# Attention scores from float32r row tiles, two heads at a time, with a new order of work on TensorE

## What was changed

q and k are split into two float32r parts instead of three bfloat16 parts. A head then needs four products of parts, 64 rows, and two heads fill the 128 rows of the array as two row tiles, each writing banks of its own. The factor 0.25 of q goes into its weights. TensorE's order for a pair of heads becomes: transposes of the even head, the mask of an even head ahead, transposes of the odd head, the scores of both heads of the pair ahead, then PV of two steps. TensorE's attention is written out in full instead of in hardware loops.

```diff
-        q_parts = nc.dram_tensor("q_parts", [3, D, N], BF16, kind="Internal").ap()
-        k_parts = nc.dram_tensor("k_parts", [3, D, N], BF16, kind="Internal").ap()
+        q_parts = nc.dram_tensor("q_parts", [2, D, N], F32, kind="Internal").ap()
+        k_parts = nc.dram_tensor("k_parts", [2, D, N], F32, kind="Internal").ap()
...
-                for dst, src, order in ((QS[s % 2], q_parts, (0, 0, 1, 1, 0, 2)), (KS[s % 2], k_parts, (0, 1, 0, 1, 2, 0))):
+                for dst, src, order in ((QS[s % 2], q_parts, (0, 1, 0, 1)), (KS[s % 2], k_parts, (0, 1, 1, 0))):
                     for g, part in enumerate(order):
-                        pieces.append((dst[g:6 * HD:6, :, :],
-                                       src[part, c * P:(c + 1) * P, b * S:(b + 1) * S].rearrange("(h d) t -> d h t", d=HD)))
+                        rows = src[part, c * P:(c + 1) * P, b * S:(b + 1) * S].rearrange("(m r) t -> r m t", r=32)
+                        for m in range(0, 4, pairs):
+                            pieces.append((dst[g:P:4, m:m + pairs, :].bitcast(F32), rows[:, m:m + pairs, :]))
...
-            def qk_half(s, qt, j, half):
-                bank = ps[:, 2 * (j % 2) + half, :]
...
-                last = mm(bank, q, KS[s % 2][0:6 * HD, j, half * BLK:(half + 1) * BLK], start=True, stop=j % 2 == 1)
-                return last if j % 2 else mm(bank, id_bf[:], m.rearrange("p a k -> p (a k)"), start=False, stop=True)
+            def mask_even(qt):
+                for half in range(2):
+                    mm(ps[:, half, :], id_bf[:], MN[:, qt, half * BLK:(half + 1) * BLK], start=True, stop=False)
+
+            def qk_pair(s, qt, m):
+                for half in range(2):
+                    for hb in range(2):
+                        part = slice(64 * hb, 64 * hb + 64)
+                        last = mm(ps[:, 2 * hb + half, :], QS[s % 2][part, m, qt * P:(qt + 1) * P],
+                                  KS[s % 2][part, m, half * BLK:(half + 1) * BLK], start=hb == 1, stop=True)
+                        if half == 1:
+                            last.then_inc(qk_done, 1)
...
-                    if ahead:
-                        pe.wait_ge(ttr_done, HPC * i + j + 2)
-                        for half in range(2):
-                            last = qk_half(*ahead, half)
-                        last.then_inc(qk_done, 1)
-                    if j >= 4 or not first:
-                        if j % 4 == 0:
-                            pe.wait_ge(exp_done, 16 * i + 2 * j)
...
-                        if j < 4:
-                            pv(prev_s, 1, j)
-                        else:
-                            pv(s, 0, j - 4)
+                    if j % 2 == 0:
+                        if ahead:
+                            pe.wait_ge(ttr_done, HPC * i + j + 3)
+                            mask_even(ahead[1])
+                        continue
...
+                    if ahead:
+                        pe.wait_ge(ttr_done, HPC * i + j + 3)
+                        qk_pair(*ahead)
+                    if j >= 4 or not first:
+                        if j % 4 == 1:
+                            pe.wait_ge(exp_done, 16 * i + 2 * j - 2)
...
+                        for piece in (j % 4 - 1, j % 4):
+                            if j < 4:
+                                pv(prev_s, 1, piece)
+                            else:
+                                pv(s, 0, piece)
...
-            attention(pe, body, end)
+            for s in range(SEC):
+                for qt in range(QT):
+                    body(s, qt)
+            end()
...
-                go(q32[x % 2], bank, ACT.Identity, bias=bias, scale=scale)
...
-                go(parts[x % SB][:, 0, :], bank, ACT.Identity, bias=bias, scale=scale).then_inc(hi_done, 1)
-                if x >= 1:
-                    mid(x - 1)
+                go(parts[x % SB][:, 0, :], bank, ACT.Identity,
+                   bias=col("L1_cond_bk", c) if key else bq4[:, c:c + 1]).then_inc(hi_done, 1)
...
-                    tt(rest[x % 2], q32[x % 2], parts[x % SB][:, 0, :], ALU.subtract).then_inc(r1_done, 1)
-                    if x >= 1:
-                        low(x - 1)
+                    stt(parts[x % SB][:, 1, :], ps[:, r % RING, :], col("L1_cond_bk", c) if key else bq4[:, c:c + 1],
+                        parts[x % SB][:, 0, :], ALU.add, ALU.subtract).then_inc(lo_done, 1)
```

More of the change, by code:

```diff
@@ L141, in build @@
             MN = early("MN", [P, QT, S], BF16)
+            with nc.sbuf_tensor("QF", [P, 16384], F32R) as QF:
+                pass
             arena_qk = early("arena_qk", [P, 16384])
@@ L163, in build @@
         ident, ones = cst(C_ID), cst(C_ONE)
-        QS = [arena_qk[:, 8192 * k:8192 * k + 4096].bitcast(BF16).rearrange("p (h t) -> p h t", t=S) for k in range(2)]
-        KS = [arena_qk[:, 8192 * k + 4096:8192 * k + 8192].bitcast(BF16).rearrange("p (h t) -> p h t", t=S)
-              for k in range(2)]
+        QS = [QF[:, 8192 * k:8192 * k + 4096].rearrange("p (m t) -> p m t", t=S) for k in range(2)]
+        KS = [QF[:, 8192 * k + 4096:8192 * k + 8192].rearrange("p (m t) -> p m t", t=S) for k in range(2)]
         PT = arena_pt[:, :].rearrange("p (e r t) -> p e r t", e=2, r=4)
@@ L181, in build @@
         rows = carve(arena_pt, D)
-        q32 = [carve(arena_pt, 512) for _ in range(2)]
-        rest = [carve(arena_pt, 512) for _ in range(2)]
         tmp = carve(arena_pt, 512)
         ada = carve(arena_pt, 2 * DC * B).rearrange("p (c b) -> p c b", b=B)
-        parts = [SC[:, HPC - SB + k, 0:768].bitcast(BF16).rearrange("p (g t) -> p g t", t=BLK) for k in range(SB)]
+        parts = [SC[:, HPC - SB + k, :].bitcast(F32R).rearrange("p (g t) -> p g t", t=BLK) for k in range(SB)]
         ew = ctxT[0:A, 0, 0:ED * A].rearrange("p (e o) -> p e o", o=A)
@@ L277, in build @@
         xt_mm, xt_done = sem("xt_mm"), sem("xt_done")
-        proj_mm, hi_done, r1_done, mid_done, lo_done, v_done, vones = (
-            sem(n) for n in ("proj_mm", "hi_done", "r1_done", "mid_done", "lo_done", "v_done", "vones"))
+        proj_mm, hi_done, lo_done, v_done, vones, wq_scaled = (
+            sem(n) for n in ("proj_mm", "hi_done", "lo_done", "v_done", "vones", "wq_scaled"))
         qk_done, ttr_done, sub_even, sub_odd, tslot_done, exp_done = (
@@ L317, in unit_free @@
         def unit_free(eng, kind, x):
-            eng.wait_ge({"t": xt_done, "qk": hi_done, "v": v_done}[kind], x + 1)
+            eng.wait_ge({"t": xt_done, "qk": lo_done, "v": v_done}[kind], x + 1)
         block = ctx.enter_context(nc.Block())
@@ L355, in _, with section_pieces, load_pieces @@
             load(sty_w2, a["sty_w2"], ld_hyp)
-            def section_pieces(s):
+            def section_pieces(s, pairs):
                 b, c = divmod(s, DC)
                 pieces = []
-                for dst, src, order in ((QS[s % 2], q_parts, (0, 0, 1, 1, 0, 2)), (KS[s % 2], k_parts, (0, 1, 0, 1, 2, 0))):
+                for dst, src, order in ((QS[s % 2], q_parts, (0, 1, 0, 1)), (KS[s % 2], k_parts, (0, 1, 1, 0))):
                     for g, part in enumerate(order):
-                        pieces.append((dst[g:6 * HD:6, :, :],
-                                       src[part, c * P:(c + 1) * P, b * S:(b + 1) * S].rearrange("(h d) t -> d h t", d=HD)))
-                return pieces
-            def load_pieces(s, first, n):
-                for dst, src in section_pieces(s)[first:first + n]:
+                        rows = src[part, c * P:(c + 1) * P, b * S:(b + 1) * S].rearrange("(m r) t -> r m t", r=32)
+                        for m in range(0, 4, pairs):
+                            pieces.append((dst[g:P:4, m:m + pairs, :].bitcast(F32), rows[:, m:m + pairs, :]))
+                return pieces
+            def load_pieces(s, pairs, first, n):
+                for dst, src in section_pieces(s, pairs)[first:first + n]:
                     load(dst, src, ld_qk[s])
@@ L382, in _ @@
                 dst = (k_parts if key else q_parts)[:, c * P:(c + 1) * P, t0:t0 + BLK].rearrange("g p t -> p g t")
-                load(dst, parts[x % SB], st_parts[x % SB])
+                load(dst, parts[x % SB].bitcast(F32), st_parts[x % SB])
                 s, third = x // 4 - 1, x % 4 - 1
@@ L390, in _ @@
                         sp.wait_ge(xt_done, 2 * NT // 4)
-                    load_pieces(s, 4 * third, 4)
+                    load_pieces(s, 4, 3 * third, 3)
             for k in range(SB):
@@ L402, in body @@
                     bias_tile(s, qt, j)
-                    if isinstance(qt, int) and 1 <= s < SEC - 1 and 1 <= qt <= 3 and j % 2 == 0:
+                    if isinstance(qt, int) and 1 <= s < SEC - 1 and 1 <= qt <= 4 and j % 2 == 0:
                         if qt == 1 and j == 0:
                             sp.wait_ge(qk_done, s * TPS)
-                        load_pieces(s + 1, 4 * (qt - 1) + j // 2, 1)
+                        load_pieces(s + 1, 2, 4 * (qt - 1) + j // 2, 1)
```

(93 more changed lines are left out.)

## The program it belongs to

```python
x = _ln(src) * (1.0 + scale) + shift                       # (2, 1024, 256)
q = (x @ Wq + bq).reshape(B, S, N_HEAD, HEAD_DIM).transpose(0, 2, 1, 3)
k = (x @ Wk + bk).reshape(B, S, N_HEAD, HEAD_DIM).transpose(0, 2, 1, 3)
v = (x @ Wv + bv).reshape(B, S, N_HEAD, HEAD_DIM).transpose(0, 2, 1, 3)
scores = jnp.einsum('bhqd,bhkd->bhqk', q / math.sqrt(HEAD_DIM), k)
scores = scores + attention_bias                           # (2, 16, 1024, 1024), float32
scores = jnp.where(src_mask, -jnp.inf, scores.astype(jnp.float32))
probs = jax.nn.softmax(scores, axis=-1).astype(v.dtype)
ctx = jnp.einsum('bhqk,bhkd->bhqd', probs, v)
```

## Baseline

| | before |
|---|---|
| median of 3 runs (lowest to highest) | 1293.49 us (1289.9 to 1298.24) |
| the profiled execution, its time | 1291.33 us |
| its span | 1289.2 us |
| mean granted TensorE clock | 0.939 of full speed |
| TensorE busy, matmuls | 1138.0 us, 88% |
| ScalarE busy | 780.9 us, 61% |
| VectorE busy | 743.1 us, 58% |
| GpSimd busy | 636.9 us, 49% |
| moved by DMA | 233.56 MB, 181 GB/s in the mean |
| share of the chain of waits: TensorE, VectorE, DMA | 83%, 9%, 3% |

### Profiler output for the unedited kernel

The page is one execution under the profiler, slowest core; times in us unless marked ns, Lnnn a source line. Parts: engine busy times, 40 slices in busy tenths (PEclk is TensorE's granted clock), DMA queues, the critical chain, the costliest instruction groups (busy, mean ns, idle before and its releaser), DMA issues.

```text
span 1289.2 us, 28794 instructions
## 1 busy us (share of the span) xinstructions
PE 1138.0 (88%) x10392; PEld 864.2 (67%) x10392; DVE 743.1 (58%) x1376; ACT 780.9 (61%) x1447; POOL 636.9 (49%) x471
## 2 busy tenths in 40 slices
PE   1495999999999999999999799879536999999995
PEld 1253666666666666666666647637436999999995
DVE  6854555555555555555555401552765678778773
ACT  1253777777777777776777341351301787787782
POOL 6841767667888867666677000000002254554443
PEclk9796899999999999999999999999655999999998
DMA  6079777779977997788776000000035677777852
GB/s 202 1 195 295 242 230 227 231 247 280 281 245 240 279 279 238 230 258 283 229 228 192 1 1 1 1 1 1 33 107 200 214 220 234 243 211 233 249 144 25
DMA packets 109214, 233.56 MB, mean 181 GB/s; under 512 B 12768, under 2 KB 59872, under 8 KB 109152
## 3 DMA queue, kind: packets, MB, share of 16 engines
q1 hardware_dynamic: 98048, 216.21, 53.0%
q0 software_dynamic: 11104, 16.52, 6.2%
HBM read 213.82 MB, written 16.78 MB: 179 GB/s over the span
## 4 chain that ended last, share of the span: by engine, by line
PE 83%; DVE 9%; DMA 3%; ACT 2%; issue 2%; POOL 1%; SPq 0%; DVEq 0%; ACTq 0%; POOLq 0%
PE ps L924 20%; PE ps L744 19%; PE ps L688 11%; PE ps L679 8%; PE ps L847 4%; PE ps L680 4%; PE ps L835 4%; PE ps L642 2%; PE ps L698 1%; PE ps L812 1%; PE ps L904 1%; PE ps L794 1%; PE ps L647 1%; DMA arena_qk<-in_x 1%; DVE tail L1380 1%
## 5 line engine op out<-in xcount | busy, mean ns | idle before, releaser
L1340 DVE CUSTOM_DVE_ANT_0 arena_b<-ps,arena_b 128x1024 f32<-128x1024 f32 x256 | 313.4, 1225 | 259.4 <-PE ps L680 135.5
L1059 ACT ACTIVATE arena_pt<-ps 128x512 f32<-128x512 f32 x512 | 290.4, 594 | 133.9 <-PE ps L744 133.8
L510 POOL TENSOR_TENSOR arena_b<-arena_b,MN 128x1024 f32<-128x1024 f32 x128 | 273.5, 2136 | 56.9 <-DMA arena_b<-in_fside 56.8
L744 PE MATMUL ps<-consts,arena_b 128*128 128x128 f32 x2048 | 278.4, 279 | 4.4 <-POOL arena_b L517 2.4
L744 PEld LDWEIGHTS ps<-consts,arena_b 128*128 128x128 f32 x2048 | 224.7, 141 | 40.4 <-ACT arena_pt L1059 25.7
L517 POOL TENSOR_SCALAR arena_b<-arena_b,rowmax 128x1024 f32<-128x1024 f32 x128 | 143.4, 1120 | 140.6 <-DVE rowmax L1340 140.2
L1043 ACT ACTIVATE arena_b<-arena_b,rowmax 128x512 f32<-128x512 f32 x256 | 183.3, 716 | 14.5 <-DVE rowmax L1340 14.3
L679 PE MATMUL ps<-arena_qk 96*128 96x512 bf16 x512 | 176.2, 385 | 8.2 <-DVE rowmax L1340 4.5
L688 PEld LDWEIGHTS ps<-arena_pt,V 128*32 128x32 f32 x4096 | 96.4, 109 | 106.5 <-issue 87.7
L688 PE MATMUL ps<-arena_pt,V 128*32 128x128 f32 x4096 | 164.3, 279 | 0.0
L582 POOL DMA_INDIRECT out_rows<-ysb,ctxT x46 | 88.2, 1917 | 128.5 <-DVE ysb L1599 110.5
(11 more groups left out here) (235 smaller groups left out, 1826.0 us busy)
## 6 DMA issues: line engine op xcount, KB each, us to landing
arena_b<-in_fside SPq DMA_DIRECT2D x256, 512.0 KB, 4.5
arena_b<-in_e_w SPq DMA_DIRECT2D x46, 1024.0 KB, 5.5
arena_qk<-q_parts SPq DMA_DIRECT2D x24, 256.0 KB, 6.7
arena_qk<-k_parts SPq DMA_DIRECT2D x24, 256.0 KB, 8.4
q_parts<-arena_b SPq DMA_DIRECT2D x8, 384.0 KB, 5.3
k_parts<-arena_b SPq DMA_DIRECT2D x8, 384.0 KB, 7.2
ctxT<-in_e_b SPq DMA_DIRECT2D x23, 128.0 KB, 5.4
MN<-in_mask POOLq DMA_DIRECT2D x1, 2048.0 KB, 12.6
```

The source lines that it names most:

```text
L510: tt(SC[:, j, :], SC[:, j, :], m.rearrange("p a k -> p (a k)"), ALU.add).then_inc(masked, 1)
L744: last = pe.transpose(ps[:, 4 + half, t * P:(t + 1) * P], SC[:, j, half * BLK + t * P:half * BLK + (t + 1) * P], ident)
L1059: go(PT[:, e, r, half * BLK:(half + 1) * BLK], ps[:, 4 + half, :], ACT.Exp, scale=-1.0).then_inc(exp_done, 1)
L1340: v.tensor_tensor_reduce(out=SC[:, j, :], in0=ps[:, 2 * (j % 2):2 * (j % 2) + 2, :].rearrange("p a k -> p (a k)"), in1=SC[:, j, :], scale= ...
```

## A guess before measuring

TensorE was taken to bound the attention. Saving (0.50 - 0.12) x 128 = 49 us, less 5 us for DMA and 1 us for the prologue, gave 1250 us as likeliest, range 1226 to 1288.

## Measured

Change in run time: -3.3%.

| | before | after |
|---|---|---|
| median | 1291.70 us (4 runs, 1288.99 to 1298.24) | 1248.67 us (4 runs, 1248.22 to 1251.04) |
| ratio to before | | 0.967, 95% interval 0.964 to 0.970 |
| the profiled execution's span | 1289.2 us | 1246.7 us |
| mean granted TensorE clock | 0.939 | 0.940 |
| TensorE busy, matmuls | 1138.0 us | 1088.7 us |

The kernel is 43 us faster.

The account below looks back on a forecast made before the run.

Parts of the forecast that it names:

- TensorE bounds the attention, so its sequence sets the time: Attention: TensorE, busy for all of the 100 us shown, sets the time; a pair falls from 4.51 to about 4.0 us.
- The two row tiles run side by side: QK of a pair: if side by side, 512 columns are paid twice, 0.43 to 0.48 us, saving about 0.4.
- The rival: QK: row tiles run in turn, weight loads exposed, 1.0 us instead of 0.85; kernel 1305 us; no chance of its own.
- Joining PV saves a switch of 0.1 us: TensorE's PV in a pair of heads: one PV block less saves one switch, 0.1 us.
- The four QK matmuls of a pair cost 0.43 to 0.48 us instead of 0.85, so QK saves about 0.4: QK on TensorE: four float32r matmuls replace four bfloat16 ones, saving about 0.4 us for a pair.
- ScalarE takes 0.12 us of it back: Attention, each pair: both heads' exponentials come closer together with PV's evacuations between them, costing 0.12 us.
- DMA gives back 5 us in the sections that load q and k: Attention's loading sections: bias about 10% faster plus a third more bytes of q and k cost 5 us.
- The prologue loses 1 us: Before attention: fewer ScalarE and VectorE passes, but a third more bytes stored and loaded; counted as 1 us lost.

## Review

### Why the prediction was right, and where its terms were off

The change makes the kernel 43 us faster (1291.7 to 1248.7 us, ratio 0.967, interval 0.964 to 0.970) because TensorE bounds the attention, and its sequence for a pair of heads became 0.35 us shorter (4.51 to 4.16 us). Two things do that. PV, the multiplication of the probabilities with V, is done once for a pair instead of twice, which saves 0.15 us. QK, the matmuls that make the scores, takes with its mask and with the transposes ahead of it 0.20 us less, because the matmuls of two heads run side by side on two row tiles, halves of 64 rows of the array that work at the same time. Joined alone in the old kernel, PV gave 21 us (1293.6 to 1272.7), and split again in the new one it cost 21 us (1248.7 to 1270.0), which leaves 23 us for the new QK with its lighter prologue. Those 23 us are a balance: without the side-by-side run, the new kernel took 53 us more (1301.8), so that the entry into the tiles and the other costs of the new QK take back more than half of what the row tiles save.

The sum came out almost exactly (1250 us forecast, 1248.7 measured), and in part by luck: the mechanism was right, but four terms were off and nearly cancelled. Joined PV and the prologue brought more than forecast, QK brought less, and what ScalarE was to take back did not come.

Point by point:

- "TensorE bounds the attention, so its sequence sets the time": right. TensorE is busy for all of the 100 us from 250 to 350 us in both kernels, at the full granted clock (1.00, the level of 2.4 GHz). In the new one ScalarE has 82.6 us of work there, and TensorE's waits for its exponentials come to 0.7 us in all of the attention.
- "The two row tiles run side by side": right, and necessary. With both heads on the same 64 rows, QK of a pair took 1.12 us instead of 0.66 and the kernel 1301.8 us, slower than before. The rival, row tiles one after the other, was put at 1305 us, which its own terms do not give: 0.15 us more for QK, 0.12 for ScalarE and 0.10 less for joined PV are 0.17 us for a pair or 22 us in all, and with 5 us for DMA and 1 us for the prologue that is about 1321 us.
- "Joining PV saves a switch of 0.1 us": right in kind, too small. The fixed part of a PV block is 0.15 us (0.58 us for 16 matmuls, 1.01 for 32), and the kernels show 0.16 us for a pair. The estimate took the switch from behind a QK block; PV's own was to be read from blocks of two lengths, of which the old trace had one. PV runs on tiles of 32 columns, with full-array transposes behind it. By the Trainium skill, "TensorEngine Tiling (Array Packing)", Key Properties, a change of tiling mode drains TensorE. Whether this drain is all of the 0.15 us, no run separates.
- "The four QK matmuls of a pair cost 0.43 to 0.48 us instead of 0.85, so QK saves about 0.4": too much. The streaming was right, 0.46 us for two matmuls in a row. But the block takes 0.66 us, and the transposes ahead of it 1.05 us to its start instead of 0.93. The entry into 64-row tiles accounts for 0.18 us: with QK over all 128 rows the same transposes took 0.87. The other 0.2 us beside the streaming belongs to float32r QK with tiles or without: four matmuls over 128 rows took 1.10 us, of which 0.92 stream, where four bfloat16 ones, two of QK and two of mask, took 0.96, of which 0.87 stream. The mask also became a block of its own, 0.51 us where its streaming is 0.43. QK with all of this saved 0.20 us, not 0.4. So TensorE's pair came to 4.16 us, not to about 4.0.
- "ScalarE takes 0.12 us of it back": did not happen. Its exponentials come closer together, but TensorE does not wait for them. This term that did not come and the undersized switches cancel by luck, which is why 0.38 us for a pair was forecast and 0.35 is there.
- "DMA gives back 5 us in the sections that load q and k": the size was right, the place wrong. From 140 to 545 us, where q and k are loaded, TensorE waits for 1.2 us in all. The time is lost once, behind the first query tile of the last section, where 3 MB of weights are queued ahead of the bias: with those loads moved to the last query tile the kernel took 1243.2 us, 5.5 us less.
- "The prologue loses 1 us": wrong in its sign. Attention starts 4.7 us earlier (131.2 to 126.5 us; 2 to 5 us over all the profiles of kernels with the old and the new prologue). The gain lies ahead of the last store of k's parts, which starts 4.4 us earlier (109.0 to 104.7 us) though it takes 0.5 us longer (10.5 to 11.0 us): ScalarE and VectorE have fewer passes to do for each block. DMA carried 320 GB/s from 100 to 140 us where it had carried 273, with rows of 2 KB instead of 1 KB stored and 4 KB instead of 2 KB loaded. What the fewer passes and the longer rows each bring was not tried.

The sum of the two profiled executions then is: 44.8 us by the pair and 4.7 by the prologue, less 6.2 us in the attention (4.3 us of longer waits, and about 2 us whose cause stays open) and 0.8 us behind it, 42.5 us.

### What to carry to other kernels

Where TensorE is the bound, count its blocks as well as its columns: each block of another kind costs 0.1 to 0.2 us here, and putting two like blocks together (21 us) brought nearly as much as the whole new QK with its prologue (23 us). Row tiles pay when the streaming they save (0.46 us for a pair) is clearly more than the entry into them (0.18 us). When the bound engine gets faster, look for bulk loads queued ahead of its steady supply: slack that hid them is gone.

### What the runs showed of the hardware

- Two 64-row tiles that write different banks stream at once: four float32r matmuls of 512 columns take 0.66 us with their switch, and 1.12 us when they share one tile. The two matmuls of a pair of tiles start within 0.01 us of each other.
- The way from full-array transposes into 64-row tiles costs 0.18 us (1.05 against 0.87 us for the transposes up to the start of QK): the weight load of the first tile starts 0.20 us behind the start of the last transpose, where that of a full-array matmul starts together with it. The way on into PV's tiles of 32 columns costs hardly more than from the full array (1.12 against 1.10 us for QK up to the start of PV).
- Float32r streams nearly as fast as bfloat16 (0.23 against 0.22 us for 512 columns), but a block of it is not as cheap: four matmuls over 128 rows took 1.10 us, four of bfloat16 0.96. The kernel with QK over 128 rows took 1280.7 us, against 1272.7 for the old bfloat16 QK with joined PV, although its prologue was shorter; the mask's own block is in that difference too. A weight load of QK is 185 to 191 ns in float32r against 98 ns in bfloat16 (those of the transposes, shown as f32 too, take 141 ns). That these loads are the extra time was not isolated. The Trainium skill, "TensorE: Matmul & The Clock Gate", section "Weight-path perf modes — Fast Weight Load (FWL) and DoubleRow", keeps the fast weight load to inputs that are not FP32. The durations here are in line with that, if float32r counts as FP32.
